# Candidate indices and the comparison count in a PSUM bank instead of SBUF

## What was changed

Two small tables move into bank 4 of PSUM: cidx is written there directly, and iota is copied there once for each tile of nodes, before the candidates are built. The comparison and the multiplication of the one-hot loop then read one operand from PSUM and one from SBUF. Bank 4 is otherwise used for the transposed adjacency of the first graph layer, earlier in the front stage.

```diff
-        cidx = sb("cidx", [P, H, NC])
...
+        cidx = bank[4][:, 0:H * NC].rearrange("p (h c) -> p h c", c=NC)
+        iota_ps = bank[4][:, H * NC:(H + 1) * NC]
...
+                    copy(iota_ps, iota[:, :]).then_inc(S["dve_step"], step())
                     copy(tf[:, :, :], ti[:, :, :]).then_inc(S["dve_step"], step())
                     dve.wait_ge(S["dve_step"], steps())
...
                     for h in range(H):
                         yield
-                        tt(hot[:, :, :], bc(fpf[:, h, :], NC), bm(iota[:, :], K),
+                        tt(hot[:, :, :], bc(fpf[:, h, :], NC), bm(iota_ps, K),
                            ALU.is_equal).then_inc(S["dve_step"], step())
                         dve.wait_ge(S["dve_step"], steps())
                         tt(hot[:, :, :], hot[:, :, :], bm(cidx[:, h, :], K), ALU.mult).then_inc(S["dve_step"], step())
```

## What the kernel has to compute

```python
scores, idx = jax.lax.top_k(sim, PK_TOPK)            # 16 of 128, two sides
idx0 = idx[0]
idx1 = idx[1] * NUM_KEYS
index = (idx0[..., :, None] + idx1[..., None, :]).reshape(b, n, HEADS, PK_TOPK * PK_TOPK)
score = (scores[0][..., :, None] + scores[1][..., None, :]).reshape(b, n, HEADS, PK_TOPK * PK_TOPK)
final_scores, pk_idx = jax.lax.top_k(score, FINAL_TOPK)
final_indices = jnp.take_along_axis(index, pk_idx, axis=-1)
...
k = jnp.einsum('bnhk,bnhkd->bnhd', kv_scores, keys_table[ind])
v = jnp.einsum('bnhk,bnhkd->bnhd', kv_scores, values_table[ind])
```

## Where the time went without the edit

| quantity | value |
|---|---|
| time, median of 3 | 11005.81 us (11005.01 to 11006.23) |
| span of the profiled execution | 11040.3 us |
| GpSimd (POOL) busy | 8209.2 us, 74% |
| TensorE (PE) busy | 7606.9 us, 69% |
| VectorE (DVE) busy | 5995.5 us, 54% |
| ScalarE (ACT) busy | 4373.5 us, 40% |
| chain of work that ended last, by engine | GpSimd 65%, issue 22%, TensorE 8%, ScalarE 2%, VectorE 1%, DMA 1% |
| indirect DMAs (line 432) | 943 shortest, 949 median, 2720 ns longest; first start 93.1, last 10819.1 us |
| line 1080 in 5000 to 5340 us | 15.80 us busy; none of it in 5150 to 5160 |

### One profiled run, no edit

The page is one execution under the profiler, slowest core; times in us unless marked ns, Lnnn a source line. Parts: engine busy times, 40 slices in busy tenths (PEclk is TensorE's granted clock), DMA queues, the critical chain, the costliest instruction groups (busy, mean ns, idle before and its releaser), DMA issues.

```text
span 11040.3 us, 121375 instructions
## 1 busy us (share of the span) xinstructions
PE 7606.9 (69%) x35104; PEld 6194.3 (56%) x35104; DVE 5995.5 (54%) x23214; ACT 4373.5 (40%) x11010; POOL 8209.2 (74%) x8218
## 2 busy tenths in 40 slices
PE   4676767766677767677766677766767666776666
PEld 3455556555565555555555565555655555655554
DVE  5465555565555555555655555655556655556532
ACT  2333444334444334443344443344443344433441
POOL 5777777777777777777777777777777777777771
PEclk7787788878877778888788888788878878888886
DMA  3333333333333333333333333333333333333330
GB/s 100 103 104 102 105 102 104 103 100 103 103 103 105 102 100 105 103 105 104 102 102 104 104 105 103 100 104 103 104 104 103 101 105 103 104 103 102 102 104 24
DMA packets 439229, 1115.92 MB, mean 101 GB/s; under 512 B 139223, under 2 KB 174298, under 8 KB 438491
## 3 DMA queue, kind: packets, MB, share of 16 engines
q0 software_dynamic: 393216, 1074.27, 34.0%
q1 hardware_dynamic: 45274, 32.91, 1.0%
HBM read 1102.45 MB, written 4.19 MB: 100 GB/s over the span
## 4 chain that ended last, share of the span: by engine, by line
POOL 65%; issue 22%; PE 8%; ACT 2%; DVE 1%; DMA 1%; POOLq 0%; ACTq 0%; DVEq 0%
POOL ring L432 65%; PE wide L604 4%; PE bank L604 3%; ACT ring L459 1%; DMA ring<-in_tables,idx_cur 1%; PE wide L726 0%; POOLq L428 0%; ACT qp L449 0%; ACT att L449 0%; PE wide L801 0%; ACT att L525 0%; PE wide L708 0%; POOLq L429 0%; ACT att L523 0%; DVE att L1123 0%
## 5 line engine op out<-in xcount | busy, mean ns | idle before, releaser
L432 POOL DMA_INDIRECT ring<-in_tables,idx_cur x8192 | 8203.1, 1001 | 2608.6 <-issue 2563.1
L604 PE MATMUL bank<-ring,ident 128*128 128x256 f32 x16384 | 4723.1, 454 | 1652.5 <-ACT ring L459 1652.2
L459 ACT ACTIVATE ring<-ring,w_cur 128x256 f32<-128x256 f32 x8192 | 3375.6, 495 | 4886.7 <-DMA ring<-in_tables,idx_cur 4819.2
L604 PEld LDWEIGHTS bank<-ring,ident 128*128 128x128 f32 x16384 | 3747.0, 234 | 2533.3 <-ACT ring L459 1738.3
L979 DVE COPY kv_acc<-bank 128x256 f32<-128x256 f32 x512 | 216.3, 423 | 1308.6 <-PE bank L604 1290.9
L449 ACT ACTIVATE att<-wide 128x512 f32<-128x512 f32 (+2 forms) x384 | 231.8, 604 | 1055.1 <-PE wide L604 631.7
L1107 DVE TENSOR_TENSOR att<-wide,causal 128x384 f32<-128x384 f32 x256 | 130.9, 553 | 829.2 <-PE wide L604 825.5
L1083 DVE TENSOR_TENSOR sim<-sim,cidx 128x800 f32<-128x800 f32 x512 | 507.9, 992 | 17.6
L1085 DVE TENSOR_REDUCE fidx<-sim 128x16 f32<-128x800 f32 x512 | 504.8, 986 | 17.4
L1080 DVE TENSOR_TENSOR sim<-fpf,iota 128x800 f32<-128x800 f32 x512 | 505.6, 987 | 9.1
L604 PE MATMUL wide<-att,in_s 128*128 128x64 f32 (+1 forms) x2560 | 493.6, 394 | 21.6 <-ACT qT L449 21.6
(11 more groups left out here) (249 smaller groups left out, 9208.1 us busy)
## 6 DMA issues: line engine op xcount, KB each, us to landing
ring<-in_tables,idx_cur POOLq DMA_INDIRECT x8192
adja<-in_adj SPq DMA_DIRECT2D x32, 256.0 KB, 3.0
adjc<-in_adj SPq DMA_DIRECT2D x32, 256.0 KB, 3.9
xa<-in_x SPq DMA_DIRECT2D x32, 128.0 KB, 2.2
out_x<-res SPq DMA_DIRECT2D x32, 128.0 KB, 2.9
in_s<-in_inT SPq DMA_DIRECT2D x1, 2336.0 KB
fcd_s<-in_fcdT SPq DMA_DIRECT2D x1, 1024.0 KB
hout_s<-in_houtT SPq DMA_DIRECT2D x1, 1024.0 KB
```

Source lines behind the costliest of these rows:

```text
L432: pool.indirect_dma_start(out=ring[:, n % RING, k, :], out_offset=None, in_=tables, in_offset=bass.IndirectOffsetOnAxis(ap=idx_cur[:, t, s ...
L459: last = act.activation(ring[:, n % RING, k, :], ring[:, n % RING, k, :], ACT.Copy, scale=w_cur[:, t, s:s + 1])
L604: return pe.matmul(out_, lhsT, rhs, start=start, stop=stop)
```

## Timing with the edit

Change in run time: -2.9%.

| | before | after |
|---|---|---|
| time, median of 4 runs | 11006.02 us (11005.01 to 11008.21) | 10687.53 us (10676.71 to 10689.41) |
| ratio, 95% interval | | 0.971 (0.9696 to 0.9723) |
| span of the profiled execution | 11040.3 us | 10687.6 us |

The kernel became 318.5 us faster. In the page of the kernel after, the costliest groups that answer to the earlier trace rows are these (busy us, mean ns of one, idle us before it and what ended most of it); line 432 is now 434, lines 1080 and 1083 are 1083 and 1086.

The account below looks back on a forecast made before the run. GpSimd's 8192 indirect DMAs were taken to bound the kernel. Removing 12.6 us of stall in each of 32 batches, about 400 us, taken as 385, gave 10,620 us, range 10,530 to 10,750; faster 0.87.

Parts of the forecast that it names:

- GpSimd's 8192 gathers, one per 1.25 us where undisturbed: GpSimd's indirect DMAs bound the kernel; undisturbed they would need 10,240 us, so about 490 of their 10,730 us are stalls.
- VectorE instructions with two SBUF sources: In the one-hot loop, these hold GpSimd's descriptor writing back; one PSUM source ends this, saving about 385 us.
- VectorE's own instructions cost the same: One-hot comparison and multiplication: a PSUM source costs no extra time; 553 ns at 384 elements is in line with 987 for 800.
- The way to a slower time that was named: Hold from VectorE's writes or length stays; PSUM lengthens both one-hot lines by a tenth, 1.3 us a batch: 11,046 us; slower 0.04.
- the hold is on the writing of descriptors: In GpSimd's gathers, a VectorE instruction with two SBUF sources was taken to hold back descriptor writing; no separate size given.
- 12.6 us of stall a batch: Stall put to the one-hot loop and expected to go: 32 batches make about 400 us, taken as about 385.
- 15.1 us for the batch: GpSimd's whole stall over the 340 us of one batch, got from 260.72 us busy in the windows.
- What was to stay: Stall in the stretch 5150:5160, which has no one-hot comparison in it: 2.5 us, expected to remain.

## Afterwards

### Why the prediction was right, and where its size was off

The kernel went from 11006.0 to 10687.5 us because VectorE's two one-hot instructions no longer hold up GpSimd, which sets the pace. The stretching of gathers that start during the comparison and the multiplication summed to 316.0 us before the change and to less than 1 us after it. The measured gain was 318.5 us.

- What bounds the kernel: the forecast was GpSimd's 8192 gathers, one per 1.25 us where undisturbed. That held: busy and idle time of the gathers fell by 352.7 us in the trace, and so did the span.
- What held the gathers: the forecast was that VectorE instructions with two SBUF sources do. It was shown with runs. With the count alone put back in SBUF the kernel took 10883.3 us, with the candidates' indices alone put back 10901.1 us, and with the count in SBUF but the chosen positions in PSUM 10686.3 us, the time of the full change. The Trainium skill says in "SBUF — State Buffer", section "Who interferes with whom", that a VectorE instruction with two SBUF inputs contends with a GpSimd instruction that reads SBUF; the traces agree, with 316 us of stretching.
- That VectorE's own instructions cost the same: right, 983 and 987 ns after, 987 and 992 before, with PSUM as a source. The way to a slower time that was named, a hold that comes of VectorE's writes or of the length of its instructions, is out by the same numbers: writes and lengths stayed, and the hold went.
- That the hold is on the writing of descriptors: not shown. The traces show that a two-source instruction holds the beginning of a gather; about 0.82 us of the gather follow the end of the holding instruction, of some 0.95 us in all. Once past that point a gather runs on through a further two-source instruction. A gather needs its 128 row indices, which lie in SBUF; that the reading of these is what is held would fit, but no run separated it.
- The size: the step that failed is 12.6 us of stall a batch (about 400 us, taken as 385). The two lines stretched 316.0 us of gathers in all, 9.9 us a batch, and 10.3 us in the very batch that was read. All the stall of that batch, but for one stretch of 10 us without the loop, had been put to the one-hot loop, and other two-source instructions of the back stage hold gathers there too: the scaling of the slice weights held one by 0.55 us, and two products of the scan held two by 0.53 us together. Busy time per window, read against one undisturbed share, also gave 15.1 us for the batch where the gathers themselves show 13.6. So the forecast of 10,620 us was 68 us too low, within its range.
- What was to stay, stayed, though it is smaller than forecast: the stall in a stretch of 10 us without the loop, put at 2.5 us a batch, is one gather held for 1.67 us by the copy of the gathered rows. In all, this copy stretched gathers by 52.1 us before and 51.8 after.
- The two tables do not share the gain between them. Moving only one leaves a gather to be held by the other line: with the multiplication alone reading two SBUF sources, 217.6 us of stretching stood at it, while 96.7 stood at it when the comparison ahead of it held most gathers first. Where heads of the loop follow one another without a break, one holding line costs a head 0.56 us, as much as both. One table alone saved 124 or 107 us, both 318.5.

### What to carry to other kernels

Where GpSimd issues the transfers that set the pace, look in the timeline at which VectorE instructions its stretched issues begin in, and give those instructions a source in PSUM if a bank is free; it cost VectorE nothing here. Take away every holding instruction of a run of them, since a gather that one lets pass is held by the next: the cost seen at one line is not what removing that line alone brings back. Sum the stall over the stretched instructions by what runs at their start, not over windows in which several suspects run.

### What the runs showed that was not expected

The two-source instructions of the one-hot loop are not held in turn. The multiplication that follows a released gather took 0.99 us beside it. The Trainium skill says in "SBUF — State Buffer", section "SBUF: two separate sides", that whichever starts first has the shared ports for the whole instruction and the other blocks fully; for a gather and a two-source instruction behind it the measurement differs, as the multiplication of the one-hot loop took at most 995 ns in all its 512 executions before the change.

A one-source copy or cast within SBUF can be held in turn. Before the change, the cast of the key indices took 281 to 294 ns in 53 of its 64 executions; the other 11 began 0.52 to 0.62 us behind the start of a gather and took 439 to 537 ns. The copy of the gathered rows took 2293 to 2332 ns in 20 executions; the other 12 began 0.53 to 0.54 us behind the start of a gather and took 2530 to 2533 ns. Counted from the shortest time of each, the delay ends 0.77 to 0.78 us behind the gather's start. What the gather does then no run shows. One of them, in the timeline of the kernel before:

```profile
783.33 0.96 POOL L432 DMA_INDIRECT ring<-in_tables,idx_cur  x1 [0.31 <-issue]
...
783.87 2.53 DVE L1102 COPY kv_c<-kv_acc 128x4096 f32<-128x4096 f32 x1 [0.20 <-DVE x1Tm L960]
```

A one-source copy within SBUF holds a gather too. The timeline of the kernel after, in the stretch 5303 to 5307 (start us, duration us, engine, line):

```profile
5303.63 2.29 DVE L1105 COPY kv_c<-kv_acc 128x4096 f32<-128x4096 f32 x1 [0.20 <-DVE x1Tm L962]
5304.06 2.69 POOL L434 DMA_INDIRECT ring<-in_tables,idx_cur  x1 [0.30 <-issue]
```

It moves 4096 elements in 2.29 us, about 1.8 a nanosecond, where the two-source lines pass 800 in 0.99 us, 0.8 a nanosecond. The gather that starts in it ends 0.83 us behind it. Unlike a two-source instruction, this copy also holds a gather that has already begun: nine gathers after the change began 0.01 to 0.27 us ahead of it and ended 0.12 us behind its end. It is the largest hold left: 51.8 of the 115.1 us by which gathers are still stretched after the change, summed over the whole trace. Short ones hold less: the cast of the key indices stretched 20 gathers by 2.0 us in all.
